# A fused cross-attention and mixture-of-experts block: weights of single jobs copied to fixed addresses, tables and slots placed elsewhere

## What was changed

The low halves of the weights (`W[.., 1, ..]`) come later within VectorE's step, behind the low half of the query, the logits and, in step 17, the third group's slots. The early table comes behind a copy of logits. The stand-in rows move from `spare` to `wqs`, are made and sent in step 17, and have a region of their own behind all experts. In step 18 GpSimd's scatters of the third group are all issued in one step, with the deviation of the last tile in between. The full table is cut in two: `held_table`, with the pads' rows, ahead of the first job's rows, `job_table` behind those of jobs 0 and 1; before, both ran behind the first job's split. The queue that loads rows issues half of the pad stores ahead of job 2's rows. ScalarE runs one gelu on a dead element behind its steps. For each single job VectorE copies the expert's first-layer weights (128x4096 float16) into `X`, and the up projection reads them there, at an address that isn't in a register. TensorE loads the expert's number once for each job, into one of two registers.

```diff
     CAP = B * L + MB
-    DUMP = (E - 1) * CAP + B * L
+    DUMP = E * CAP
     GT = UNROLL
...
-    xs = nc.dram_tensor("token_rows", [E * CAP, RW], I32).ap()
+    xs = nc.dram_tensor("token_rows", [E * CAP + MB, RW], I32).ap()
...
         named = setup_view(NU * E, "spare")[0:1, :].rearrange("p (j e) -> p j e", j=NU)
-        zrows = setup_view(RW, "spare")
+        lent["wqs"] = [wqs[:, :, :, :].rearrange("p s k n -> p (s k n)").bitcast(F32), 0]
+        zrows = setup_view(RW, "wqs")
         weighed = xn[:, :, :].rearrange("p a d -> p (a d)")[:, 0:NU * E].rearrange("p (j e) -> p j e", j=NU)
-        upto = setup_view(E * E, "spare").rearrange("p (e k) -> p e k", e=E)
+        upto = setup_view(E * E, "wqs").rearrange("p (e k) -> p e k", e=E)
         uexp, urow, srow = (probT[0:1, 4 * D + o:4 * D + o + n]
...
         xb = rows[:, 0:4, :].rearrange("p (a h) d -> p a h d", a=2)
+        W1s = X[:, :, :].rearrange("p t d -> p (t d)").bitcast(F16).rearrange("p (a k s f) -> p a k s f", a=2, k=KD, s=2)
         xbT = probT[:, 0:4 * D].bitcast(F16).rearrange("p (a n) -> p a n", a=2)
...
         held = sb("held", [P, 1], F32)
+        idle = sb("idle", [P, 1], F32)
         mx = sb("mx", [P, 2, H], F32)
...
         blk_ready = sem("blk_ready")
+        w1_copied = sem("w1_copied")
         early_made = sem("early_made")
...
                 sp.wait_ge(rows_sent[k], 32 * (NT // GT - 1))
-            for i in range(EP):
-                load_rows(i)
+            load_rows(0)
+            load_rows(1)
             sp.wait_ge(blk_ready, 1)
...
             for e in range(E):
+                if e == E // 2:
+                    for i in range(2, EP):
+                        load_rows(i)
                 sp.reg_load(r, padi[0:1, e:e + 1])
...
-                pool.wait_ge(w_lo, by_pool(NT - 1))
-                pool.wait_ge(w_lo_v, by_vector(NT - 1))
+                pool.wait_ge(q_ps, NT)
                 pool.memset(zrows, 0.0).then_inc(zero_made, 1)
...
-            def scatter(k, g):
-
-                for c in range(2):
+            def scatter(k, g, ways=(0, 1)):
+
+                for c in ways:
                     pool.indirect_dma_start(
...
+            def scatter_while_last_tile(s, u, grp):
+
+                pool.wait_ge(xn2_ready, NT - 2)
+                pool.wait_ge(slots_ready, grp + 1)
+                pool.wait_ge(row_meta, grp * 2 + 2)
+                pool.wait_ge(held_made, grp)
+                pool.tensor_tensor(held[:, :], neghalf[:, 0:1], neghalf[:, 0:1], ALU.mult).then_inc(held_made, 1)
+                scatter(0, grp)
+                scatter(1, grp)
+                pool.wait_ge(xn2_ready, NT - 1)
+                scatter(2, grp, (0,))
+                deviation(s, u)
+                scatter(2, grp, (1,))
+                pool.wait_ge(xn2_ready, NT)
+                scatter(3, grp)
+
             def step(s, u, grp):
+                if s == NT + 1:
+                    stand_in_rows()
+                    stand_in_sent()
                 if s == NT + 2:
-                    stand_in_rows()
+                    scatter_while_last_tile(s, u, grp)
+                    return
                 if grp is not None and u == 2:
...
                     scatter(0, grp)
-                    if s == NT + 2:
-                        deviation(s, u)
                     scatter(1, grp)
-                    if s == NT + 2:
-                        stand_in_sent()
-                if grp is not None and u == 3:
+                if grp is not None and u == 3 and s != NT + 3:
                     pool.wait_ge(xn2_ready, min(s - GT, NT))
...
                         inverse_deviation(c)
-                if s != NT + 2:
-                    deviation(s, u)
+                deviation(s, u)
                 j = s - WS
...
+            act.activation(idle[:, :], gains[:, 0:1], ACT.Gelu_apprx_tanh)
+
...
             pe.wait_ge(w_lo_v, by_vector(NT - 1))
-            ereg = pe.alloc_register("block_expert")
+            ereg = [pe.alloc_register(f"block_expert{a}") for a in range(2)]
+            expert = {}
...
                     pe.wait_ge(blk_ready, 3)
-                pe.reg_load(ereg, blk_e[0:1, i:i + 1])
-                return pe.snap(ereg, min_val=0, max_val=E - 1)
+                pe.reg_load(ereg[i % 2], blk_e[0:1, i:i + 1])
+                return pe.snap(ereg[i % 2], min_val=0, max_val=E - 1)
...
                 per = 512 // w
-                e = expert_of(i)
+                e = expert[i] = expert_of(i)
                 xT = xbT[:, i % 2, 0:2 * KD * w].rearrange("p (s k n) -> p s k n", s=2, k=KD)
                 pe.wait_ge(xbT_sb, i + 1)
+                if i >= NP:
+                    pe.wait_ge(w1_copied, i - NP + 1)
                 for s in range(first_step[i], first_step[i + 1]):
...
                                                          for ws, xp in ((0, 0), (0, 1), (1, 0))]):
-                            mm = pe.matmul(hbank[s % NS][:, m * w:(m + 1) * w],
-                                           We[:, at(e), k, ws, f * P:(f + 1) * P].rearrange("p o n -> p (o n)"),
+                            w1c = (W1s[:, i % 2, k, ws, f * P:(f + 1) * P] if i >= NP else
+                                   We[:, at(e), k, ws, f * P:(f + 1) * P].rearrange("p o n -> p (o n)"))
+                            mm = pe.matmul(hbank[s % NS][:, m * w:(m + 1) * w], w1c,
                                            xT[:, xp, k, :], start=(n == 0), stop=(n == 3 * KD - 1))
...
                 per = 512 // w
-                e = expert_of(i)
+                e = expert[i]
...
                                       rstd2[:, a, :], ALU.subtract, ALU.mult).then_inc(xn2_ready, 1)
-                if s == NT + 3:
-                    early_table()
                 t, a = s - 3, (u + 1) % 2
...
                     dve.bn_aggr(mv2[:, a, :], stat2[:, a, :]).then_inc(mv2_done, 1)
+                if isinstance(s, int) and s == 0:
+                    block_diagonal_keys()
+                t, a = s, u % 2
+                if live(t):
+                    dve.wait_ge(q_hi, NG * (t + 1))
+                    for g in range(NG):
+                        dve.scalar_tensor_tensor(out=qT[:, a, 1, g, :], in0=pQ[:, g * P:(g + 1) * P],
+                                                 scalar=qb16[:, g:g + 1], in1=qT[:, a, 0, g, :],
+                                                 op0=ALU.add, op1=ALU.subtract).then_inc(q_lo, 1)
                 t = s - 5
...
                     dve.tensor_copy(logit[:, t, :], pO[:, LO:LO + E]).then_inc(logit_sb, 1)
+                if s == NT + 3:
+                    early_table()
+                if s == NT + 1:
+                    share_out(grp, grp * GT)
+                    give_slots(grp, grp * GT)
                 j = s - WS
...
                                                  in1=W[:, j * 2 + c, 0, :], op0=ALU.mult, op1=ALU.subtract).then_inc(w_lo_v, 1)
-                if isinstance(s, int) and s == 0:
-                    block_diagonal_keys()
-                t, a = s, u % 2
-                if live(t):
-                    dve.wait_ge(q_hi, NG * (t + 1))
-                    for g in range(NG):
-                        dve.scalar_tensor_tensor(out=qT[:, a, 1, g, :], in0=pQ[:, g * P:(g + 1) * P],
-                                                 scalar=qb16[:, g:g + 1], in1=qT[:, a, 0, g, :],
-                                                 op0=ALU.add, op1=ALU.subtract).then_inc(q_lo, 1)
                 if isinstance(s, int) and s == 1:
...
                     select_experts(grp, grp * GT)
-                if grp is not None and u == 1:
+                if grp is not None and u == 1 and s != NT + 1:
                     share_out(grp, grp * GT)
...
-            def full_table():
+            def held_table():
...
+            def job_table():
+
+                nonlocal nfin
                 dve.memset(pastP[:, EU:, 0:1], 1.0).then_inc(final_done, 1)
...
+            copy_reg = dve.alloc_register("copied_expert")
+
+            def weights_copy(i):
+                if i == NP:
+                    dve.wait_ge(x1_sent, 16 * NT)
+                dve.wait_ge(h_ps, first_step[i - 1])
+                dve.reg_load(copy_reg, blk_e[0:1, i:i + 1])
+                e = dve.snap(copy_reg, min_val=0, max_val=E - 1)
+                dve.tensor_copy(W1s[:, i % 2, :, :, :].rearrange("p k s f -> p (k s f)"),
+                                We[:, at(e), 0:KD, :, :].rearrange("p o k s f -> p (o k s f)")).then_inc(w1_copied, 1)
+
...
+            held_table()
             xb_copy(0)
             xb_copy(1)
+            job_table()
             for i in range(NJ):
...
                 split(i)
-                if i == 0:
-                    full_table()
+                if i + 2 >= NP and i + 2 < NJ:
+                    weights_copy(i + 2)
```

More of the change, by code:

```diff
@@ L1220, in step @@
                     dve.bn_aggr(mv2[:, a, :], stat2[:, a, :]).then_inc(mv2_done, 1)
-                t = s - 5
-                if live(t):
```

(12 more changed lines are left out.)

## The program it belongs to

```python
x = x + tanh(g_xattn) * cross_attention(layernorm(x), context, mask)   # x: 2 x 1024 x 256, 16 heads, 77 keys
x = x + tanh(g_ffn) * moe(layernorm(x))

def moe(x):                                       # 8 experts, the best 2 of each token
    probs = softmax(x @ gate_w)                   # 256 x 8
    w, idx = top_k(probs, 2);  w = w / sum(w)
    h = gelu(einsum("bnd,edf->benf", x, w1))      # w1: 8 x 256 x 1024
    y = einsum("benf,efd->bend", h, w2)           # w2: 8 x 1024 x 256
    return einsum("bne,bend->bnd", comb, y)       # comb holds w at idx, else 0
```

## The kernel as it stood

| what | value |
|---|---|
| time, median of 3 runs (lowest to highest) | 448.64 us (445.28 to 451.61) |
| profiled execution: its own time, span | 447.32 us, 445.1 us |
| TensorE matmul busy | 365.2 us, 82% |
| VectorE busy | 263.7 us, 59%; 113.96 us from 40 to 170 us |
| ScalarE busy, GpSimd busy | 195.2 us, 181.5 us |
| idle time of TensorE before L816 that ended with VectorE's qT (L1237) | 9.0 us |
| VectorE cast, 128x512 float32 to float16 (L1374), mean of 78 | 431 ns |

### Profiler output for the unedited kernel

How to read it: one execution, slowest core, us unless ns; L and a number is a source line. 1 busy time by engine, 2 the same in 40 slices (tenths; PEclk the granted TensorE clock), 3 DMA queues, 4 the chain that set the end, 5 groups by cost and what they waited for, 6 DMA issues and landing times.

```text
span 445.1 us, 10382 instructions
## 1 busy us (share of the span) xinstructions
PE 365.2 (82%) x3458; PEld 319.2 (72%) x3458; DVE 263.7 (59%) x682; ACT 195.2 (44%) x362; POOL 181.5 (41%) x258
## 2 busy tenths in 40 slices
PE   0736878889898986329699999999999999999990
PEld 0625767768787786318589989999889989877770
DVE  0368988799889898636815555555555554443420
ACT  1246999786966972005123333333333333322210
POOL 7315483477755873762102222222222222332121
PEclk9956899676866785558979999999999999999996
DMA  6999990001100200242432223222322222241212
GB/s 202 296 382 303 325 328 19 20 13 63 62 13 25 98 26 12 100 146 63 127 70 49 49 49 49 49 49 49 51 50 49 37 37 37 37 63 25 25 13 24
DMA packets 31144, 38.85 MB, mean 87 GB/s; under 512 B 3435, under 2 KB 27960, under 8 KB 31096
## 3 DMA queue, kind: packets, MB, share of 16 engines
q1 hardware_dynamic: 22856, 28.38, 20.5%
q0 software_dynamic: 7248, 9.72, 12.1%
q10 hardware_dynamic: 992, 0.09, 0.2%
HBM read 25.28 MB, written 12.90 MB: 86 GB/s over the span
## 4 chain that ended last, share of the span: by engine, by line
PE 62%; DVE 17%; issue 7%; DMA 5%; SPq 2%; ACT 2%; POOL 2%; POOLq 0%; DVEq 0%; ACTq 0%
PE pS L940 24%; PE pP L959 21%; PE pO L796 7%; DMA prob<-in_v_b 2%; DVE mx L1169 2%; DVE qT L1237 2%; DVE prob L1176 2%; DVE X L1211 1%; PE pP L787 1%; DVE stat L1216 1%; DVE att L1205 1%; PE pO L851 1%; PE pO L915 1%; DMA rows<-token_rows 1%; POOL token_rows L529 1%
## 5 line engine op out<-in xcount | busy, mean ns | idle before, releaser
L592 POOL DMA_INDIRECT out<-rows,blk_tok x39 | 61.0, 1564 | 174.7 <-ACT rows L725 145.7
L940 PE MATMUL pS<-probT,W 128*128 128x256 f16 (+1 forms) x1104 | 118.2, 263 | 0.0
L940 PEld LDWEIGHTS pS<-probT,W 128*128 x1104 | 99.9, 100 | 15.4 <-issue 0.3
L959 PE MATMUL pP<-W 128*128 x936 | 105.9, 273 | 3.4 <-issue 3.0
L959 PEld LDWEIGHTS pP<-W 128*128 128x128 f16 x936 | 90.8, 98 | 15.1 <-issue 4.5
L1374 DVE CAST W<-prob 128x512 f16<-128x512 f32 x78 | 33.6, 431 | 94.0 <-PE pP L959 76.6
L714 ACT ACTIVATE prob<-pS 128x512 f32<-128x512 f32 x78 | 46.7, 598 | 62.4 <-PE pS L940 62.4
L725 ACT ACTIVATE rows<-pP,blk_w 128x256 f32<-128x256 f32 x39 | 16.8, 472 | 93.3 <-PE pP L959 93.3
L1376 DVE TENSOR_TENSOR W<-prob,W 128x512 f16<-128x512 f32 x78 | 54.0, 692 | 2.7
L577 POOL TENSOR_TENSOR W<-W 128x256 f16<-128x256 f32 x72 | 46.0, 671 | 7.0 <-ACT W L702 7.0
L796 PE MATMUL pO<-vbd,probT 128*128 128x51 f32 (+1 forms) x320 | 47.3, 304 | 0.0
(11 more groups left out here) (189 smaller groups left out, 399.3 us busy)
## 6 DMA issues: line engine op xcount, KB each, us to landing
W<-in_w SPq DMA_DIRECT2D x16, 1024.0 KB, 6.0
rows<-token_rows SPq DMA_DIRECT2D x39, 132.5 KB, 2.6
X<-in_x SPq DMA_DIRECT2D x4, 512.0 KB, 9.7
out<-X SPq DMA_DIRECT2D x16, 128.0 KB, 1.8
token_rows<-W SPq DMA_DIRECT2D x8, 132.5 KB, 1.9
out<-rows,blk_tok POOLq DMA_INDIRECT x39, 4.0
token_rows<-rows,sloti POOLq DMA_INDIRECT x32, 2.9
prob<-in_wkT SPq DMA_DIRECT2D x1, 256.0 KB
```

The source lines that it names most:

```text
L592: pool.indirect_dma_start(out=out[:, :], out_offset=bass.IndirectOffsetOnAxis(ap=blk_tok[:, n:n + 1], axis=0), in_=yb[:, i % 2, h, :], in_ ...
L940: mm = pe.matmul(hbank[s % NS][:, m * w:(m + 1) * w], We[:, at(e), k, ws, f * P:(f + 1) * P].rearrange("p o n -> p (o n)"), xT[:, xp, k, : ...
L959: mm = pe.matmul(ybank[i % 2][:, h * D:(h + 1) * D], hidS[:, s % NS, hp, m * w + h * P:m * w + (h + 1) * P], We[:, at(e), 2 + f // (KF // ...
```

## Timing with the edit

| | before | after |
|---|---|---|
| time, median (lowest to highest) | 450.12 us (445.28 to 451.61, 4 runs) | 422.68 us (420.54 to 423.90, 4 runs) |
| profiled execution: its own time, span | 447.32 us, 445.1 us | 420.54 us, 418.5 us |

A forecast was written before the change was run, and what follows sets the result against it. The prediction followed TensorE in all four places, idle in one of them, and summed 5 + 6 + 8 + 3 = 22 us, from 448.6 to about 427 us, range 420 to 435.

The forecast's parts named there:

- four parts: Four places in the kernel: first row store 5 us, fourth block 6, single jobs 8, attention 3; 22 us in all.
- Single jobs: Up and down projections of the seven late jobs: fixed weight addresses and the expert kept save 9 us, counted as 8.
- five times about 1.1: Late up projections of 48 matmuls: 4.14 us with register-addressed weights against 2.88 for the first, about 1.1 us saved in each.
- Seven gaps of 0.5 us: TensorE's gap of 0.47 us ahead of each down projection goes when the expert is kept, 0.5 us each.
- The full table: Fourth block: table and pads ten microseconds sooner remove 3.8 us of idle time and 2.3 of slow clock, 6 us.
- The first row store: Start of the first block: sooner slots, and stand-in stores and fills off GpSimd's queue, bring it 5 us sooner.
- the credit of 2.4 us for the sooner slots: Ahead of the first block: the weights' low halves, 2.35 us of VectorE, go behind the slots, making these 2.4 us sooner.
- Attention: Attention steps: the query's low half goes ahead on VectorE; of TensorE's 9 us idle on it, 3 us return.
- The third: The share of TensorE's 9 us idle on the query expected back, 3 us, since VectorE is busy 88% there.
- The rival that didn't come: Copies and scatters block each other, single jobs VectorE-bound at 9 us or more, first split delayed: about 452 us; slower 0.02.

## Review

### Why the prediction was right, and where its terms were off

**The main cause of the outcome.** The forecast was 22 us in four parts, 448.6 to about 427. The kernel went from 450.1 to 422.7 us, and the largest part, 12.2 us of 26.6 in the profiled spans, came from the seven single jobs on TensorE. 9.2 us of it belong to fixed addresses of the first-layer weights: with VectorE's copies taken out, so that TensorE again addressed the weights through a register, the single stage took 52.6 us instead of 43.4. Another 3.1 us (55.7 to 52.6) belong to loading the expert's number once for each job: with that alone the idle gap of 0.46 to 0.53 us ahead of each down projection was 0.16 us ahead of the first and under 0.05 ahead of the others. The mechanism is the instruction rate: 48 matmuls of 128 columns took 4.1 to 4.3 us with an address in a register (86 to 89 ns each, with two register operations of 46 ns on the sequencer for every three) and 2.68 us (56 ns each) without. Fixed addresses in the original tile, without any copy, gave the same 2.68 us, so neither the other tile nor the copy itself matters. The pairs kept their registers and didn't change (147.2 us in both). Their products have 256 columns and take 109 ns each, about twice the 56 ns of 128 columns at a fixed address, so the register operations add nothing that shows there.

**Single jobs: mechanism right, size too small.** The prediction put them at 9 us and counted 8; they brought 12.2. The mis-sized term is "five times about 1.1", what the fixed address saves in the five late up projections; the two early ones, for which the sequencer had a lead, were put at nothing. From the start of an up projection to the start of its down, the five took 4.27 to 4.30 us with the register loaded once and 2.68 with fixed addresses: 1.6 each, 8.0 us in all, and the two early ones gained 1.1 together. Seven gaps of 0.5 us, 3.5, were nearly right (3.1 measured). VectorE's copy was bounded at 3.4 us from a float32 cast; it took 1.22 us for 4096 float16 elements in 128 lanes, and no job's up projection waited for it.

The Trainium skill, in "TensorE: Matmul & The Clock Gate", Back-to-back issue gap, gives about 81 ns for each pair of weight load and 128-column matmul sustained in a real kernel, and about 56 ns for the isolated gap of a single matmul. By the 81 ns, 5 to 8 ns less than the 86 to 89 of the traces, the copies would have brought 1 to 2 us in the five late up projections, an estimate. This trace differs from that figure: with fixed addresses 48 pairs in a row took 56 ns each, and the measurement decides.

**The full table: right.** The rows of the fourth job wait for pad stores, and these for a table that was made behind the first job's split. The prediction named 3.8 us of idle time and 2.3 us for one up projection at a lower granted clock, 6 in all; the stretch became 6.8 us shorter. With the table and pads put back alone, the idle time of 3.81 us and an up projection of 7.4 us instead of 5.24 returned, 6.2 us. The clock granted to TensorE was 0.66 on average from 220 to 230 us before, partly at 1.2 and partly at 2.4 GHz, and 1.00, all at 2.4 GHz, from 200 to 250 us after: the idle time cost more than its own length.

**The first row store: sum nearly right, parts wrong.** Forecast 5 us sooner, measured 4.1 (33.5 to 29.4 us from the last max reduction to the first up projection). The step that failed is the credit of 2.4 us for the sooner slots (the places in `token_rows` that GpSimd's scatters of the third group need); that the sum came so near is luck. With the slots alone put back behind the weights' low halves only 0.7 us was lost. The slots were 2.3 us sooner, but GpSimd's small multiply and its first scatter now run beside VectorE's weight work and take 2.9 us instead of 1.4, so the second and every later scatter was 1.0 us sooner; and the last one took 0.5 us longer to land, why wasn't tried. The other 3.4 us came with the rest of the change. Of these, 2.3 lie ahead of the start of the last of the eight scatters, and the traces show two places: the two stand-in stores, which held the scatters up by 1.2 us, are gone from between them, and GpSimd no longer stands idle for 1.0 us until the last tile's mean is there, since other scatters run meanwhile. Neither was tried singly. The 1.1 us between that scatter and the first up projection weren't tried either; 0.85 of them is the last row load, which took 3.15 us to land before, beside the fourth group's scatters, and 2.30 with the slots put back.

**Attention: right way, size near, path not shown.** Forecast 3 us, a third of the 9 us for which TensorE stood idle for the query. The query's low half moved ahead of the weights' low halves, alone and in the kernel before, gave a median of 443.7 us beside 448.9, 5 us (the ratio, 0.981 with an interval of 0.975 to 0.987, would make it 8); put back alone in the kernel after, the median went from 422.7 to 427.0. From the first to the last max reduction, six profiles with the new order took 127.6 to 133.5 us (mean 130.8), two with the old one 132.7 and 136.8. But the path that the prediction took, idle time of TensorE given back, isn't shown. With the query alone moved, TensorE's idle time on it fell from 9.0 to 2.8 us, while its busy time from 40 to 160 us stayed (102.8 and 102.2 us) and the last max reduction started no sooner (167.1 and 167.4 us): in that profile the idle time came back as other waits. The third was a guess and stays one.

**What wasn't tried.** ScalarE's gelu on a dead element moved a table load of 1.28 us from 201.27 us to 186.49, ahead of the jobs; the first gelu that counts still starts 2.8 us behind the start of the first up projection, as before, so no gain from it shows. The early table's new place was tried only together with the rest.

**The rival that didn't come.** The way to slower was that the copies and GpSimd's scatters hold each other up, and that the longer table delays the first split. The copies and the scatters do touch: scatters beside a copy took 2.2 to 2.5 us instead of 1.56, and one copy 1.42 instead of 1.22. The Trainium skill, in "Advanced Engine Details and Errata", VectorE Performance Modes, says that VectorE's instructions in a two-port mode and GpSimd's interfere with and block each other; the trace agrees in that both got longer, and whether the copy ran in such a mode no run here shows. But the output scatters run behind TensorE's work: from the last matmul to the end it is 11.4 us, 11.1 before, and 11.0 with fixed addresses and no copies. In the chain that ended last, the output scatters hold 48% of the last 63 us, each one waiting for the one before it to land. Two of them took 5.6 and 5.8 us to land, 4.0 without the copies; at the end they follow each other every 4.5 us, where TensorE's jobs come every 5.5, so they catch up. This chain cost 0.3 to 0.4 us; it is the next limit and hardly a cost yet. The longer table delayed nothing on TensorE: the first split began as it ended, at 198.7 us, and the down projection that needs it began at 205.4 without idle time ahead of it.

### What to carry to other kernels

Where a matmul is short, look at what the sequencer does for each: an address in a register costs it instructions that 256-column products (109 ns each) hid here and 128-column products (56 ns each without them) didn't. If the data that the register chooses can be copied to a fixed place by an engine with time to spare, the copy is worth its price. A gap of fixed length ahead of a dependent stage, put down to "issue", points to a register load that comes without a lead. When a wait is taken away, count the lower granted clock behind it too: 3.8 us of idle time were worth 6.2. And when an instruction is made ready sooner, look at what it will then run beside: slots 2.3 us sooner brought the scatters forward by 1.0.

### What the runs showed of the hardware

- Weight load and matmul of 128 columns, float16, at full granted clock: 56 ns a pair with fixed addresses, 86 to 89 with the weights' address in a register; with 256 columns and a register 109 ns. 256 columns at a fixed address weren't measured.
- With a register, the up projections of the first two single jobs, each behind 48 products of 109 ns, took 2.9 and 3.1 us: their register operations began 1.3 us ahead of the products. Those of the third job and later took 4.3 us, with register operations 0.1 us ahead.
- VectorE copied 128x4096 float16 in SBUF in 1.22 us, 1.42 us once beside a scatter that GpSimd issued; a scatter beside a copy held GpSimd for 2.2 to 2.5 us instead of 1.56.
- With the query's low half in the new place, the attention steps took 127.6 to 133.5 us from the first to the last max reduction in six profiles, with granted clocks from 60 to 100 us between 0.91 and 0.76; single profiles can't show an effect of 3 us there.
